# A two-layer graph network on one core: ScalarE copies the runs' sums, group sums later, finer chunks, last statistics on VectorE

### What is the reference?

```python
h   = gelu(x @ W_pre + b_pre)
x1  = x + segment_sum(h[src] * edge_attr, dst)               # layer 0
y   = gelu(gelu(x1 @ W1 + b1) @ W2 + b2)
x2  = layernorm(x + x1 + y)
deg = segment_sum(1, dst); dinv = rsqrt(max(deg, 1))          # layer 1
t   = x2 @ W_lin.T + b_lin
agg = segment_sum(t[src] * dinv[src] * dinv[dst], dst)
out = layernorm(x2 + relu(agg + x2 @ W_root.T + b_root))
```

### Which lines change?

A run's sum is copied by ScalarE from PSUM to one of four slots in SBUF (`run_sums`) as soon as the run's last product is done; TensorE begins the next run of that bank after the copy, and VectorE adds from SBUF, one unit later than before. Up to four runs may wait for their addition (three before), and while counting goes on a run no longer waits for the one before to be added. A wide group's sum is added two units after its last unit (one before). Tiles 39 to 42 become two chunks of two tiles, and the last chunks' phases follow one another at other rates. The last set of 625 nodes is cut in two (three tiles and two tiles of 125), the output has five slots instead of four, and for the last two sets VectorE computes the variance that GpSimd computed and scales half of the tiles that ScalarE scaled.

```diff
-FINE = (0,) + tuple(range(3, NT - 5, CT)) + (NT - 4, NT - 2, NT)
+FINE = (0,) + tuple(range(3, NT - 9, CT)) + tuple(range(NT - 8, NT, 2)) + (NT,)
-RATE, RATE_LAST = 1.25, (1.5, 2, 3, 3, 5, 8)
+RATE, RATE_LAST = 1.25, (2, 3, 5, 5, 6, 8)
-ZS = 4
+KS = 4
+ZS = 5
+BY_VECTOR = 2
-SETS = (0, 5, 10, 15, 20, 25, 30, 35, 40, 45, 50)
+SETS = (0, 5, 10, 15, 20, 25, 30, 35, 40, 45, 48, 50)
...
-    added = [min(last_unit(g) + LATER, ALL_UNITS) for g in range(GROUPS)]
+    added = [min(last_unit(g) + (2 * LATER if g < WIDE else LATER), ALL_UNITS) for g in range(GROUPS)]
...
         if last:
+            order.append(("keep", r))
             waiting.append((u, r))
...
     def flush(u):
-        while waiting and waiting[0][0] < u:
+        while waiting and waiting[0][0] < u - 1:
             order.append(("dense", waiting.pop(0)[1]))
...
-                while len(waiting) > 2:
+                while len(waiting) >= KS:
                     order.append(("dense", waiting.pop(0)[1]))
...
-                if open_run or not (waiting and u <= built + 1):
-                    next_piece(u, next(n for until, n in LEAST if u < until))
+                next_piece(u, next(n for until, n in LEAST if u < until))
...
+        run_sums = sb("run_sums", [D, KS, DN])
...
+            def keep_run(r):
+                act.wait_ge(s_used, runs[r][1] + 1)
+                if r >= KS:
+                    act.wait_ge(s_dense, r - KS + 1)
+                act.copy(run_sums[:, r % KS, :], sums(r)[0:D, 0:DN]).then_inc(s_run_kept, 1)
...
-                    for t in range(tiles):
+                    for t in range((tiles + 1) // 2 if by_vector(c) else tiles):
                         last = act.activation(z[0:GD, s, t, :], z[0:GD, s, t, :], ACT.Identity,
...
             def dense(r):
-                run_sum = sums(r)[0:D, 0:DN]
+                run_sum = run_sums[:, r % KS, :]
...
-                dve.wait_ge(s_used, q + 1)
+                dve.wait_ge(s_run_kept, r + 1)
...
             def begin_run(r):
                 if run_before(r) is not None:
-                    pe.wait_ge(s_dense, run_before(r) + 1)
+                    pe.wait_ge(s_run_kept, run_before(r) + 1)
...
+            if p == 3 and by_vector(c):
+                dve.wait_ge(s_stat[1], n + 1)
+                # the variance in six operations, with waits on s_mean_v
...
+            if p == 6 and by_vector(c):
+                dve.wait_ge(s_shift, n + 1)
+                for t in range((tiles + 1) // 2, tiles):
+                    last = dve.tensor_scalar(z[0:GD, s, t, :], z[0:GD, s, t, :], inv[0:GD, s, t:t + 1],
+                                             shift[0:GD, s, t:t + 1], ALU.mult, ALU.add)
+                last.then_inc(s_y_rest, 1)
```

More of the change, by code:

```diff
@@ L374, in build @@
         rooms = {c: room for room, sets in ((counts_raw[:], (0, 1, 2, 3, 7)), (hots_raw[:], (4, 5, 6)),
-                                            (edg[:].rearrange("p s j d -> p (s j d)"), (8, 9)))
+                                            (edg[:].rearrange("p s j d -> p (s j d)"), (8, 9, 10)))
                  for c in sets}
@@ L456, in build @@
         s_dense = sem("s_dense")
+        s_run_kept = sem("s_run_kept")
         s_taken = sem("s_taken")
@@ L515, in build @@
         s_y = sem("s_y")
+        s_y_rest = sem("s_y_rest")
         s_out = [sem(f"s_out{s}") for s in range(ZS)]
@@ L520, in build @@
         s_sum = sem("s_sum")
+        s_mean_v = sem("s_mean_v")
         s_var = sems("s_var")
@@ L618, in by_rows, with by_vector, of_its_kind @@
             return tab[set_nodes(c), :].rearrange("(t p) d -> p t d", p=GD)
+        def by_vector(c):
+            return c >= FINALS - BY_VECTOR
+        def of_its_kind(n, c):
+            return n // FINALS * BY_VECTOR + c - (FINALS - BY_VECTOR) if by_vector(c) else \
+                n // FINALS * (FINALS - BY_VECTOR) + c
         def set_bank(c):
@@ L775, in step_1 @@
                     sp.wait_ge(s_y, n + 1)
+                    if by_vector(c):
+                        sp.wait_ge(s_y_rest, of_its_kind(n, c) + 1)
                     rows = by_rows(out, c)
@@ L864, in mean_and_var @@
                 m, g, q, v, eps = (t[0:GD, s, 0:tiles] for t in (mean, gap, gap_sq, spread, eps_degs))
+                k = of_its_kind(n, c)
                 pool.wait_ge(s_stat[1], n + 1)
@@ L867, in mean_and_var @@
                 pool.tensor_tensor(v, dev_even, dev_odd, ALU.add).then_inc(s_mean[1], 1)
-                pool.wait_ge(s_mean[1], n * 2 + 1)
+                pool.wait_ge(s_mean[1], k * 2 + 1)
                 pool.tensor_tensor(q, g, g, ALU.mult)
                 pool.tensor_tensor(v, v, eps, ALU.add).then_inc(s_mean[1], 1)
-                pool.wait_ge(s_mean[1], n * 2 + 2)
+                pool.wait_ge(s_mean[1], k * 2 + 2)
                 pool.tensor_scalar(q, q, D / 4.0, None, ALU.mult).then_inc(s_sum, 1)
                 pool.tensor_tensor(m, even, odd, ALU.add)
-                pool.wait_ge(s_sum, n + 1)
+                pool.wait_ge(s_sum, k + 1)
                 pool.tensor_tensor(v, v, q, ALU.add).then_inc(s_var[1], 1)
-            for c in range(FINALS):
+            for c in range(FINALS - BY_VECTOR):
                 mean_and_var(c, c)
@@ L977, in step_1 @@
                 if p == 4:
-                    act.wait_ge(s_var[1], n + 1)
+                    if by_vector(c):
+                        act.wait_ge(s_mean_v, of_its_kind(n, c) * 3 + 3)
+                    else:
+                        act.wait_ge(s_var[1], of_its_kind(n, c) + 1)
                     act.activation(inv[0:GD, s, 0:tiles], spread[0:GD, s, 0:tiles], ACT.Sqrt, scale=1.0 / D
@@ L990, in _ @@
                 what = item[0]
+                if what == "keep":
+                    keep_run(item[1])
                 if what == "meta":
@@ L1147, in node_stage_1 @@
                 last.then_inc(s_stat[1], 1)
+            if p == 3 and by_vector(c):
+                k = of_its_kind(n, c)
+                even, dev_even, odd, dev_odd = (bns[0:GD, s, 0:tiles, q] for q in (1, 2, 4, 5))
+                m, g, q, v, eps = (t[0:GD, s, 0:tiles] for t in (mean, gap, gap_sq, spread, eps_degs))
+                dve.wait_ge(s_stat[1], n + 1)
+                dve.tensor_tensor(g, even, odd, ALU.subtract)
+                dve.tensor_tensor(v, dev_even, dev_odd, ALU.add).then_inc(s_mean_v, 1)
+                dve.tensor_tensor(m, even, odd, ALU.add)
+                dve.wait_ge(s_mean_v, k * 3 + 1)
+                dve.scalar_tensor_tensor(out=q, in0=g, scalar=D / 4.0, in1=g, op0=ALU.mult, op1=ALU.mult)
+                dve.tensor_tensor(v, v, eps, ALU.add).then_inc(s_mean_v, 1)
+                dve.wait_ge(s_mean_v, k * 3 + 2)
+                dve.tensor_tensor(v, v, q, ALU.add).then_inc(s_mean_v, 1)
             if p == 5:
@@ L1345, in dense @@
             def dense(r):
-                e, q, is_apart, takes = runs[r]
-                run_sum = sums(r)[0:D, 0:DN]
+                e, _, is_apart, takes = runs[r]
+                run_sum = run_sums[:, r % KS, :]
                 high = upper[:, (e - SPLIT) * DN:(e - SPLIT) * DN + DN] if e >= SPLIT else None
```

### What does the profiler show before the change?

The page is one execution under the profiler, slowest core; times in us unless marked ns, Lnnn a source line. Parts: engine busy times, 40 slices in busy tenths (PEclk is TensorE's granted clock), DMA queues, the critical chain, the costliest instruction groups (busy, mean ns, idle before and its releaser), DMA issues. The chain is left out here.

```text
span 1619.6 us, 20856 instructions
## 1 busy us (share of the span) xinstructions
PE 1047.8 (65%) x7455; PEld 881.4 (54%) x7455; DVE 736.7 (45%) x1442; ACT 509.5 (31%) x846; POOL 832.9 (51%) x915
## 2 busy tenths in 40 slices
PE   3353445554545755665867856878879787838787
PEld 3352233343333633554755656767768687737786
DVE  6018535565645455454444634632313234433465
ACT  0110444554645444354444434540000000000015
POOL 7347655566565463464444534464454564555203
PEclk9976767777756876886888978898878888968888
DMA  6422454465445544564656656676656576635553
GB/s 152 126 57 64 135 184 142 138 196 185 143 145 180 169 149 163 179 213 156 204 172 182 215 177 204 198 212 187 183 155 193 148 210 161 175 76 143 139 141 77
DMA packets 185668, 260.24 MB, mean 161 GB/s; under 512 B 68600, under 2 KB 163832, under 8 KB 178968
## 3 DMA queue, kind: packets, MB, share of 16 engines
q1 hardware_dynamic: 158278, 215.57, 42.4%
q0 software_dynamic: 26992, 42.82, 11.5%
q10 hardware_dynamic: 290, 0.45, 0.1%
HBM read 173.12 MB, written 85.62 MB: 160 GB/s over the span
## 5 line engine op out<-in xcount | busy, mean ns | idle before, releaser
L855 POOL DMA_INDIRECT gath<-table_h,srcs x791 | 775.4, 980 | 682.8 <-DVE msg L1244 460.7
L1494 PE MATMUL bank_q<-piece_raw,early_late 128*96 128x250 bf16 x3453 | 473.4, 290 | 90.8 <-issue 80.7
L1494 PEld LDWEIGHTS bank_q<-piece_raw,early_late 128*96 128x96 bf16 x3453 | 417.5, 134 | 124.1 <-issue 108.0
L944 ACT CAST counts_raw<-bank_q 128x490 bf16<-128x490 f32 x400 | 281.4, 748 | 341.9 <-remote 159.5
L1472 PE MATMUL bank_q<-hots_raw 128*128 128x245 bf16 x834 | 174.6, 305 | 213.6 <-ACT counts_raw L944 133.5
L1440 PE MATMUL seg<-onehot,msg 128*97 128x128 f32 (+1 forms) x1662 | 259.1, 312 | 40.7 <-issue 20.9
L1440 PEld LDWEIGHTS seg<-onehot,msg 128*97 128x97 f32 x1662 | 237.7, 198 | 54.5 <-issue 30.2
L1472 PEld LDWEIGHTS bank_q<-hots_raw 128*128 128x128 bf16 x834 | 70.2, 105 | 286.9 <-ACT counts_raw L944 160.2
L1340 DVE TENSOR_TENSOR hots_raw<-counters,kb 128x1024 bf16<-128x1024 bf16 (+1 forms) x157 | 107.1, 682 | 202.5 <-PE bank_q L1472 97.3
L944 ACT CAST counts_raw<-bank_b 128x490 bf16<-128x490 f32 x200 | 149.9, 750 | 139.8 <-remote 56.6
L1342 DVE TENSOR_TENSOR hots_raw<-counters,kb 128x1960 bf16<-128x1960 bf16 (+1 forms) x157 | 182.6, 1163 | 0.0
(11 more groups left out here) (196 smaller groups left out, 643.0 us busy)
## 6 DMA issues: line engine op xcount, KB each, us to landing
counts_hbm<-counts_raw SPq DMA_DIRECT2D x50, 1531.2 KB
piece_raw<-counts_hbm SPq DMA_DIRECT2D x250, 250.0 KB
edg<-in_edge SPq DMA_DIRECT2D x166, 240.0 KB
gath<-table_h,srcs POOLq DMA_INDIRECT x791
piece_raw<-counts_hbm SPq DMA_DIRECT2D x38, 125.0 KB
piece_raw<-counts_hbm SPq DMA_DIRECT2D x25, 187.5 KB
counts_raw<-counts_hbm SPq DMA_DIRECT2D x4, 625.0 KB
gath<-x_hbm SPq DMA_DIRECT2D x10, 234.4 KB
```

Of the source, the lines that this page charges most:

```text
L855: pool.indirect_dma_start(gath[0:k, u % GS * UT + j, :], None, table[0], bass.IndirectOffsetOnAxis(ap=srcs[0:k, t:t + 1], axis=0)).then_in ...
L944: act.copy(counts[:, k % 2, :, i * WD:(i + 2) * WD].rearrange("p a (w n) -> p w a n", w=2), counted).then_inc(s_kept, 1)
L1494: mm = pe.matmul(sums(r)[0:D, 0:DN], parts[:, FINE[c] + i, part, :], rows, start=(first and i == 0 and part == 0), stop=(last and i == til ...
```

### What were the times without the change?

| | |
|---|---|
| time, median of 3 (range) | 1611.39 us (1604.8 to 1612.89) |
| profiled execution | 1621.43 us, span 1619.6 us, granted clock 0.813 |
| TensorE matmul | 1047.8 us busy, 65% |
| TensorE weight load | 881.4 us, 54% |
| VectorE | 736.7 us, 45% |
| ScalarE | 509.5 us, 31% |
| GpSimd | 832.9 us, 51% |
| DMA | 260.24 MB, mean 161 GB/s |

### What happened to the run time?

The kernel now needs 1.6% more time.

The changed kernel is slower: median 1639.57 us of 10 runs (1619.22 to 1652.36) against 1612.6 us of 10 runs before, ratio 1.0155 with a 95% interval of 1.0105 to 1.0205. The forecast of 1589 us had the wrong sign, and its range ended at 1613 us. The profiled execution took 1648.1 us (span 1646.3), 8.5 us over the median, so a stage in it can be some microseconds long by chance.

What follows compares the result with a forecast made beforehand. Where the change acts, TensorE was taken to bound the kernel through its order rather than its capacity, with VectorE coupling the other engines. The terms summed as 1611 - 16 - 4 - 2 = 1589 us, range 1558 to 1613 us.

Steps and rivals of the forecast that it cites:

- some 270 us of VectorE standing: 700 to 1540 us: VectorE's waits for run sums, copies and group sums mostly vanish; only their cost to TensorE shows.
- 16 us of it back: TensorE regains 12 us from 900 to 1300 us and about 4 us over the rest of the body.
- 12 us of TensorE's 96 idle us: 900 to 1300 us: about an eighth of TensorE's 96 us of idle time is given back, 12 us.
- the gaps of 900 to 1100 us: TensorE busy 143.66 of 200 us there; with 1100 to 1300 us, gaps put at a fifth to a quarter.
- ScalarE's idle time: After counting: ScalarE, busy 8.58 of 200 us, can take each bank's sum to SBUF.
- cancel against earlier pieces: Counting stage: copies delay ScalarE's count copies, which was let cancel against pieces coming earlier, net nothing.
- Its worst case: Counting stage: queued copies hold up count copies, about 20 us lost against 10 won, 1621 us; slower by over 0.5%: 0.14.
- 4 us back: Tail: fifth slot avoids a 3.90 us wait, 1.90 us scaling is split, about 2 us given back; net 4 us.
- gave them 2 us: Finer chunks let sums begin before the last gathers, worth perhaps 2 us.

Runs made afterwards that it cites:

- The new end alone: Kernel before with only eleven sets, five output slots, and VectorE's statistics and half the scaling for the last two sets: 1621.94 us against 1623.06, ratio 1.0033.

### Why was the forecast wrong?

**The main cause.** The change sends each run's sum from PSUM through a copy by ScalarE before VectorE adds it. Those copies cost the time, most of it after the counting stage, where ScalarE's own work for the chunks of nodes stands behind copies that wait for TensorE. With the copies alone, and the list of work of the kernel before, the time was 1.0199 of before (1.0108 to 1.029); with copies only for the runs that begin after counting, 1.0133 (1.0083 to 1.0183); the whole change is at 1.0155 (1.0105 to 1.0205). From unit 112 to unit 166 the profiles without copies take 467 to 475 us and those with them 481 to 498 us.

**VectorE's waits were taken for a cost to TensorE.** This is the step that failed. The forecast read some 270 us of VectorE standing for run sums and group sums, expected most of it to go, and gave TensorE 16 us of it back. Most of the wait did go from where it stood, and came back beside it, since VectorE was waiting for TensorE all along. From 900 to 1300 us, where 12 us of TensorE's 96 idle us were to come back, none of its waits in the kernel before is for an addition: 36.8 us are for count copies, 2.5 us for the one-hot blocks of counting, and 55.2 us are gaps that the trace puts down to no engine. (The forecast also read the gaps of 900 to 1100 us as a quarter at most; they are 28%.) Before, in the counting stage (530 to 1080 us), VectorE's idle time in front of its one-hot blocks and its two kinds of run sums was:

```profile
L1340 DVE TENSOR_TENSOR hots_raw<-counters,kb 128x1024 bf16<-128x1024 bf16 x87 | 59.4, 683 | 83.4 <-PE bank_q L1472 35.7 <-PE bank_b L1472 26.0 <-remote 15.2
...
L1366 DVE TENSOR_TENSOR sumT<-sumT,bank_q 96x250 f32<-96x250 f32 x18 | 7.4, 410 | 78.6 <-PE bank_q L1494 41.4 <-remote 34.6 <-issue 2.6
...
L1364 DVE COPY upper<-bank_q 96x250 f32<-96x250 f32 x11 | 4.6, 415 | 78.6 <-PE bank_q L1494 37.4 <-remote 34.5 <-issue 6.7
```

After, in the same stretch:

```profile
L1391 DVE TENSOR_TENSOR hots_raw<-counters,kb 128x1024 bf16<-128x1024 bf16 (+1 forms) x89 | 60.8, 683 | 274.1 <-PE bank_q L1523 132.5 <-remote 92.9 <-PE bank_b L1523 45.2
...
L1417 DVE TENSOR_TENSOR sumT<-sumT,run_sums 96x250 f32<-96x250 f32 x18 | 7.5, 415 | 0.7 <-issue 0.2
```

The 78.6 us in front of one addition fell to 0.7, and the 83.4 us in front of the one-hot blocks rose to 274.1, with TensorE's count products as the releaser. The question that should have been put is the reverse one: how long TensorE waits for VectorE. These are its waits in the kernel before, from unit 112 to the last edge product, 1104 to 1572 us (us, times, longest):

```profile
PE seg L1440 <- DVE msg L1244: 12.7, 2, 11.7
...
PE bank_q L1494 <- DVE sumT L1366: 4.1, 3, 1.7
PE seg L1440 <- DVE onehot L1228: 2.7, 2, 2.1
```

For the additions it waits 4.1 us, and 15.4 us more for messages and one-hots, which may stand behind additions in VectorE's order. With 2.5 us more for a chunk's `colsT`, TensorE's named waits for VectorE are 22.0 us in these 468 us, whatever VectorE's own waits summed to; the 82.4 us of gaps beside them have no releaser in the trace.

**The copy has a price of its own, which the sum left out after counting.** It put ScalarE's idle time there (8.58 of 200 us busy) as room that costs nothing. Room is not what counts: ScalarE walks its list in order, so a copy that waits for its run's last product holds up all that stands behind it, and that includes a chunk's phases. Two profiles from one chip with the same list of work from unit 136 to unit 166, one without copies and one with them after counting, differ by 18.6 us there: 8.9 us more of idle TensorE and 9.7 us more of busy TensorE, at a granted clock of 0.81 instead of 0.84, both means of the two levels 1.2 and 2.4 GHz. All of the 8.9 us lie in units 136 to 140, in which one chunk goes through its phases. There ScalarE began the chunk's `y` 8.71 us after its product instead of 0.06 us, behind a copy that had waited 6.17 us, and `inv` 3.14 us after VectorE's part instead of 0.04; VectorE's next messages and TensorE's next edge products came later by that. By TensorE's own waits in the whole stretch it is 7.2 us more for messages and one-hots, 4.2 us for `y` and 1.7 us for `xr`, and some 4 us less elsewhere. The changed kernel shows the same from unit 112 to the last edge product: VectorE stood 33.9 us for `y` where it was 4.3 us, and TensorE 8.1 us for `xr` where it was 0.1 us.

Each copy of 364 ns also stands in series between a run's last product and the addition that VectorE waits for in place. For its price the Trainium skill, VectorE: DVE Perf Modes, section "The TRN2 errata", gives ScalarE's operations from PSUM to SBUF as 172 cycles and one per element at 1.2 GHz; for 250 elements that is an estimate of 352 ns, and the trace agrees with 364. That rotating banks should hide the emptying of a bank is said in the Trainium skill, Perfetto Trace Analysis, section "Matmuls"; in this trace they already did, with 3.7 us of TensorE's time standing for a bank between units 136 and 166 without copies, and 2.6 us with them.

**The counting stage.** The forecast let the copies' delays there cancel against earlier pieces. Between units 52 and 112 the time was 580.5 us before and 578.6 us after, and the other profiles scatter from 571 to 603 us without parting the kernels with copies from those without, so nothing here speaks against that term. Its worst case, copies that wait in ScalarE's queue and hold up what stands behind them, had the right engine and the right mechanism, but for the count copies of this stage; what was held up were the chunks' phases after it.

**The end.** The forecast gave 4 us back. The waited-for store is gone and the sets' part is short, but in the profiles the end, from the last edge product, grew by 6.1 us, with the granted clock at 0.81 for 0.91. The new end alone measured 1.0033 of before (0.9987 to 1.0079): no gain that can be measured.

**The finer chunks.** The forecast gave them 2 us. Alone they measured 1.0043 of before (0.9997 to 1.009): no gain, and a cost of up to 0.9% is not excluded. The later sums of wide groups alone measured 0.9961 (0.9899 to 1.0023): they were no cost.

**What stays open.** The parts' ratios have intervals of about half a per cent to either side, so the shares of the finer chunks and of the end are not settled, nor is it settled whether the later additions give part of the copies' cost back (1.0199 without and 1.0089 with them, intervals that overlap). The copies cost 1.0199 in all and 1.0133 after counting alone, with intervals that overlap, so a share in the counting stage is not excluded. That ScalarE's late phases make the idle time is read from start times and waits that agree in all eleven profiles, one for each kernel; no run isolates it, for instance by placing the phases ahead of the copies. The 9.7 us of busy TensorE stay open: that the lower clock follows from the added idle time was not tried, and from unit 112 to the last edge product the changed kernel has 9.9 us more of busy TensorE than the kernel before at a mean clock of 0.83 in both.

### What carries over to other kernels?

A long wait on an engine is a gain only if another engine waits for that engine in turn: read who waits for the waiter, and bound the gain by those rows (here some 20 us after counting, against some 270 us on VectorE's side). A copy on an idle engine is not free: while it waits for its input, all later work of that engine stands behind it (a chunk's `y` came 8.71 us late here), and where the consumer waits for the value itself it lengthens every hand-over. It pays only where the producer was waiting for the buffer. When a change bundles four edits, run each alone before explaining the sum.

### What did the runs show of the hardware that was not expected?

Reading a run's sum from SBUF made VectorE's addition no faster than from PSUM: 415 to 417 ns against 410 to 411 ns for 96x250 in f32. VectorE's plain copy of the same size did become faster, 284 ns (13 in the changed kernel) against 414 ns (13 before). TensorE's own gaps that nothing in the profile explains ("issue" in front of the products of pieces) are larger than all its named waits for VectorE and ScalarE there: 58.2 us between 1110 and 1540 us in the changed kernel, with some 30 us of such waits, and 57.4 us before, with some 20 us.
